# Tying the addition of each tile to a gather, and one-hots from a padded row of numbers

**Profile.** The page is one execution under the profiler, slowest core; times in us unless marked ns, Lnnn a source line. Parts: engine busy times, 40 slices in busy tenths (PEclk is TensorE's granted clock), DMA queues, the critical chain, the costliest instruction groups (busy, mean ns, idle before and its releaser), DMA issues.

```text
span 1108.4 us, 25044 instructions
## 1 busy us (share of the span) xinstructions
PE 973.4 (88%) x6713; PEld 860.6 (78%) x6713; DVE 748.1 (67%) x2588; ACT 527.0 (48%) x1137; POOL 828.6 (75%) x846
## 2 busy tenths in 40 slices
PE   2589999988989989889899899998898899988997
PEld 1379887877877778778788788787787787877887
DVE  6698876676666666766676667666666666676663
ACT  2566654444444445444444444444444444444441
POOL 7777777777777777777777777777777777777770
PEclk9889999999999999999999999999999999999999
DMA  5852333333333333333333333333333333333330
GB/s 169 295 169 55 92 107 111 109 112 108 108 108 108 108 111 106 112 112 107 107 111 112 106 112 109 106 107 110 109 110 108 106 112 108 108 108 109 109 107 27
DMA packets 62639, 124.92 MB, mean 113 GB/s; under 512 B 15828, under 2 KB 33838, under 8 KB 62494
## 3 DMA queue, kind: packets, MB, share of 16 engines
q0 software_dynamic: 38512, 103.28, 32.9%
q1 hardware_dynamic: 9950, 13.65, 3.7%
q10 hardware_dynamic: 14032, 6.35, 2.0%
HBM read 113.62 MB, written 9.60 MB: 111 GB/s over the span
## 4 chain that ended last, share of the span: by engine, by line
PE 41%; DMA 33%; POOL 14%; issue 7%; DVE 1%; SPq 1%; ACT 1%; POOLq 0%; ACTq 0%; DVEq 0%
DMA rows<-x_parts,src 31%; PE win_ps L948 21%; PE agg_ps L958 17%; POOL rows L457 14%; DMA x_in<-x 2%; PE win_ps L1035 1%; PE win_ps L984 1%; ACT ring L545 1%; SPq L414 1%; PE win_ps L941 0%; DMA w<-type_rest 0%; PE win_ps L921 0%; POOLq L456 0%; PE win_ps L983 0%; DMA raw<-x,src 0%
## 5 line engine op out<-in xcount | busy, mean ns | idle before, releaser
L457 POOL DMA_INDIRECT rows<-x_parts,src x746 | 737.7, 989 | 227.3 <-issue 117.6
L545 ACT COPY ring<-win_ps 128x451 f32 x831 | 464.9, 559 | 523.2 <-PE win_ps L948 509.3
L948 PE MATMUL win_ps<-hot,rows 128*128 128x480 f32 x1662 | 574.2, 431 | 93.7 <-DMA rows<-x_parts,src 83.4
L958 PEld LDWEIGHTS agg_ps<-ring,w 128*128 128x128 f32 x3936 | 552.1, 191 | 45.9 <-DVE ring L805 2.3
L958 PE MATMUL agg_ps<-ring,w 128*128 128x128 f32 x3936 | 560.9, 275 | 3.8 <-ACT agg_sb L564 2.0
L847 DVE TENSOR_TENSOR ring<-ring,win_ps 128x41 f32 x831 | 188.4, 227 | 326.5 <-ACT ring L545 321.9
L745 DVE TENSOR_SCALAR hot<-iota,key_f 128x480 fp32r<-128x480 f16 x831 | 402.1, 485 | 0.4 <-issue 0.2
L948 PEld LDWEIGHTS win_ps<-hot,rows 128*128 128x128 f32 x1662 | 255.4, 192 | 148.1 <-DMA rows<-x_parts,src 132.7
L463 POOL DMA_INDIRECT raw<-x,src x85 | 89.0, 1047 | 25.9 <-issue 22.6
L941 PEld LDWEIGHTS win_ps<-hot_node,hot_type 128*128 128x128 bf16 x831 | 81.4, 100 | 28.2 <-DVE hot_type L757 17.0
L941 PE MATMUL win_ps<-hot_node,hot_type 128*128 128x12 bf16 x831 | 85.6, 170 | 17.1 <-DVE hot_type L757 11.8
(11 more groups left out here) (85 smaller groups left out, 239.5 us busy)
## 6 DMA issues: line engine op xcount, KB each, us to landing
rows<-x_parts,src POOLq DMA_INDIRECT x746
x_parts<-x_out SPq DMA_DIRECT2D x12, 512.0 KB
x_in<-x SPq DMA_DIRECT2D x12, 256.0 KB
out<-out_sb ACTq DMA_DIRECT2D x48, 64.0 KB
x_blk<-x ACTq DMA_DIRECT2D x47, 64.0 KB
w<-relation_w SPq DMA_DIRECT2D x8, 320.0 KB
raw<-x,src POOLq DMA_INDIRECT x85
w<-dst_main SPq DMA_DIRECT2D x1, 415.0 KB
```

The costliest lines, as they stand in the source:

```text
L457: pool.indirect_dma_start(rows[0:n, k].rearrange("p c d -> p (c d)").bitcast(F32), None, x_parts, bass.IndirectOffsetOnAxis(ap=src[0:n, t: ...
L545: nc.scalar.copy(ring[:, :, bass.ds(start + 1, WIN - 1)], win_ps[bank_of(t)][:, :, 1:WIN]).then_inc(copied, 1)
L948: ins = nc.tensor.matmul(banks[bank_of(t)][:, 0:R * WIN], rows[:, k, part, :], hot[:, t % HOTS], start=False, stop=(part == PARTS - 1), sk ...
L958: ins = nc.tensor.matmul(agg_ps[:], w[:, r, :], ring[:, r, bass.ds(seg, BLOCK)], start=(r == 0), stop=(r == COLS - 1))
```

**Old kernel.**

| what | value |
|---|---|
| median of 3 runs | 1109.95 us (1108.78 to 1110.18) |
| profiled execution, its own time | 1110.22 us |
| span of its profile | 1108.4 us |
| TensorE (PE) busy | 973.4 us, 88% |
| GpSimd (POOL) busy | 828.6 us, 75% |
| VectorE (DVE) busy | 748.1 us, 67% |
| ScalarE (ACT) busy | 527.0 us, 48% |

**Computes.**

```python
seg = edge_dst.astype(jnp.int32) * r + edge_type.astype(jnp.int32)
S = jax.ops.segment_sum(h[edge_src], seg, num_segments=n * r).reshape(n, r, d)
cnt = jax.ops.segment_sum(jnp.ones(edge_src.shape, h.dtype), seg, num_segments=n * r).reshape(n, r)
agg = jnp.einsum('nrd,rdf->nf', S, relation_weights) + cnt @ rFeatures
h = agg * norm
h = jax.nn.relu(h + h @ loop_weight)
# in the caller: norm = max(in-degree, 1) ** -0.5
x = _layernorm(x + h, axis=-1)
```

**Patch.** VectorE's addition of tile t now waits until the instruction of gather t + 3 has ended on GpSimd (`engine_sem`, a signal at that end, not at the landing of the data), and the one-hot of tile t + 7 is made behind that addition instead of ahead of it. The one-hot reads its numbers as 15 runs of 32, each padded to 33, where it read 480 numbers in one run. TensorE now always waits for the one-hots of its pair of tiles.

```diff
 AHEAD = 7
+BEHIND = 3
+HOT_ROWS = 15
+HOT_RUN = R * WIN // HOT_ROWS
+assert HOT_ROWS % 2 and HOT_ROWS * HOT_RUN == R * WIN
...
+        iota_rows = sb("iota_rows", [P, HOT_ROWS, HOT_RUN + 1], FP16)
...
+        gather_issued = sem("gather_issued")
...
                     pool.indirect_dma_start(
                         rows[0:n, k].rearrange("p c d -> p (c d)").bitcast(F32), None, x_parts,
-                        bass.IndirectOffsetOnAxis(ap=src[0:n, t:t + 1], axis=0)).then_inc(gathered[k], 16)
+                        bass.IndirectOffsetOnAxis(ap=src[0:n, t:t + 1], axis=0), engine_sem=gather_issued).then_inc(
+                            gathered[k], 16)
...
             nc.vector.tensor_copy(iota[:], iota_i)
+            nc.vector.tensor_copy(iota_rows[:, :, 0:HOT_RUN], iota_i.rearrange("p (a b) -> p a b", a=HOT_ROWS))
...
             def one_hot(t, buffer):
-                nc.vector.tensor_scalar(hot[:, buffer], iota[:], key_f[:, column(t)], None, ALU.is_equal).then_inc(
-                    hot_ready, 1)
+                nc.vector.tensor_scalar(hot[:, buffer].rearrange("p (a b) -> p a b", a=HOT_ROWS), iota_rows[:, :, 0:HOT_RUN],
+                                        key_f[:, column(t)], None, ALU.is_equal).then_inc(hot_ready, 1)
...
-                        if known_less(t + AHEAD, USED):
-                            one_hot(t + AHEAD, (t + AHEAD) % HOTS)
...
                         a = ring[:, :, bass.ds(start, 1)]
+                        dve.wait_ge(gather_issued, min(t + BEHIND + 1, USED))
                         nc.vector.tensor_tensor(a, a, win_ps[bank_of(t)][:, :, 0:1], ALU.add).then_inc(added, 1)
+                        if known_less(t + AHEAD, USED):
+                            one_hot(t + AHEAD, (t + AHEAD) % HOTS)
...
-                    if len(before) < len(pair):
-                        pe.wait_ge(hot_ready, pair[-1] + 1)
+                    pe.wait_ge(hot_ready, pair[-1] + 1)
```

More of the change, by code:

```diff
@@ L463, in gather @@
                 pool.indirect_dma_start(
-                    raw[:, t % RAW], None, x, bass.IndirectOffsetOnAxis(ap=src[:, t:t + 1], axis=0)).then_inc(gathered[k], 16)
+                    raw[:, t % RAW], None, x, bass.IndirectOffsetOnAxis(ap=src[:, t:t + 1], axis=0),
+                    engine_sem=gather_issued).then_inc(gathered[k], 16)
             pool.wait_ge(first_src_loaded, 16)
```

**Outcome.** The kernel now needs 1.8% less time.

The changed kernel takes 1090.56 us (median of 8 runs, 1089.45 to 1092.12) against 1110.57 us for the kernel before (8 runs, 1108.16 to 1112.28): 20.0 us less, ratio 0.9821 with a 95% interval of 0.981 to 0.9833. The span of its profile is 1088.4 us.

A forecast was written before the change was run, and what follows sets the result against it. The prediction took GpSimd's gathers to bound the kernel. Of 32 us to go if every gather fell to the median, it took 27 us: 1110 - 27 = 1083 us, range 1072 to 1104.

The forecast's parts named there:

- same: Whole kernel: time unchanged by the change, chance 0.06, against faster 0.82 and slower 0.12.
- GpSimd sets the pace: Middle of the run, 300 to 1000 us: a gather every 1.29 us, 0.99 + 0.30 idle; GpSimd never rests, VectorE has slack.
- One-hots and gathers hold each other up: GpSimd and VectorE side by side: gathers take 989 ns in the mean against 946 median, one-hots 0.64 us against 0.46.
- an input whose rows do not touch: One-hot's input on VectorE: rows that do not touch were to take it off the contended path, at near 0.65 us.
- The one-hot, tied to the end of a gather, starts in the gap before the next: VectorE's one-hot: tied to a gather's end, it was to start in GpSimd's 0.30 us gap between gathers.
- Stretched gathers have a one-hot in their second half, or other VectorE work beside them: Gathers in the timeline before: the stretched ones, up to 1402 ns, were read as overlapped by such VectorE work.
- The one-hot near 0.65 us, off the contended path, 141 us more work for VectorE inside its idle time: VectorE: 831 x 0.17 = 141 us of added one-hot work, inside 326.5 us of idle time before additions.
- The mis-sized term: GpSimd's 746 gathers: 746 x 0.043 = 32 us if all fell to the median; 27 us taken, some stretch staying.
- the 85 first gathers: First gathers on GpSimd, 1047 ns each: expected to gain a few us.
- The rival, VectorE falling behind at the clears and releasing banks late: At the clears: 1.5 us lost in each of 49 blocks gives 1157 us, a smaller loss about 1125; slower 0.12.

**Why the prediction was right.**

The prediction was 1083 us with a range of 1072 to 1104; 1090.56 us lies in it, and the sign is right. The gain is 1.8%, or 20 us, where 2.4%, or 27 us, was forecast; if "faster" is counted from 2% on, this is the "same" that was given 0.06.

The main cause: the kernel runs at the pace of GpSimd's gathers, and one-hots on VectorE made those gathers longer; the change takes that away. The gathers' sum fell from 737.7 to 717.5 us, 20.2 us, and the time by 20.0 us. In all variants the time followed that sum within 2.3 us: with the 15 padded runs alone 718.7 us and a time 20.9 us less, with 16 runs 739.5 us and 0.5 us less, with the wait alone 711.0 us and 27.0 us less.

Step by step:

- GpSimd sets the pace: right. 0.99 us per gather and 0.30 us between gathers made the 1.29 us per tile; the 0.30 us stayed in every run, and each microsecond off the gathers came off the end.
- One-hots and gathers hold each other up: right, and the runs show how. With the numbers in 16 padded runs the one-hot took 485 ns, a gather 991 ns, and the kernel 1111.6 us against 1112.11; with 15 runs, nothing else changed, they were 705 ns, 963 ns and 1091.23 us. It is the fast form of the one-hot that conflicts with a gather, and 15 runs switch it off. The reason that the prediction gave for it, an input whose rows do not touch, is not enough: the rows of the 16 runs don't touch either. That it is the odd count is the likely reading; the length of a run (32 against 30) changed with it. The Trainium skill ("VectorE: DVE Perf Modes", "What auto-detection actually checks") says that a single-source operation with source and destination in SBUF uses both ports if their outermost counts are both even or equal. The trace agrees if the output, whose 15 runs touch, counts as one run of 480.
- The one-hot, tied to the end of a gather, starts in the gap before the next: half right. The wait puts it not into the 0.30 us gap but about 0.1 us behind the start of the next gather, and that is a place without conflict: in the kernel before, one-hots that began 0.06 us ahead of to 0.37 us behind a gather's start stretched none of 39 gathers. With the wait and the old fast one-hot the kernel took 1085.13 us. So form and wait are two cures for one ill; either alone gives at least the 20 us.
- Stretched gathers have a one-hot in their second half, or other VectorE work beside them: wrong for the gather that it was read from, the one at 602.02 us. The one-hot that stretched it had begun 0.07 us ahead of it, at 601.95: its end, 0.39 us behind the gather's start, less 0.13 us, accounts for 0.26 of the 0.27 us. The one at 602.65, in its second half, added nothing more. A start 0.39 to 0.47 us behind a gather's start cost it at most 0.1 us, one from 0.48 us on nothing, and one just ahead of it up to 0.25 us.
- The one-hot near 0.65 us, off the contended path, 141 us more work for VectorE inside its idle time: the size was somewhat low (705 ns, busy time up by 915.1 - 748.1 = 167 us), the conclusion right: 143 us of idle time remain in front of the additions, and GpSimd was not held up (227 us of idle time before its gathers, as before). The slow form brought nothing on top of the wait, though: the whole change takes 5.4 us more than the wait with the fast one-hot (medians, 1090.56 against 1085.13), for a reason told in the next item.
- The mis-sized term: 27 us off the gathers where 20 were measured. I left 5 of the 32 us for other VectorE work; 11.8 us stayed, 7.2 of them beside the merge of ring segments (one per block) and 3.3 beside the comparisons that make `hot_type`, the one-hots of the edge types (two per block). Both have two inputs in SBUF, and both stretch a gather that starts while they run, until their own end + 0.82 us: that fits 33 of 34 gathers that began during a merge and 77 of 80 that began during such a comparison, within 0.012 us. They could have been read before the change: there, the gathers that began during one or the other were longer by 5.2 and 5.3 us in all. In the changed kernel the merge started 0.36 to 0.39 us ahead of a gather in 24 of 48 blocks. Moving it behind the addition took its part from 7.2 to 0.7 us and the time to 1086.19 us. With the fast one-hot and the wait, the same merges cost 1.4 us without being moved. The "few us" that I expected from the 85 first gathers didn't come either (89.0 and 88.8 us).
- The rival, VectorE falling behind at the clears and releasing banks late, cost nothing that shows: GpSimd's idle time before gathers is 227 us in both.

On contention the Trainium skill ("SBUF — State Buffer", "Who interferes with whom") states that VectorE in a two-port mode contends with GpSimd, and with two SBUF inputs contends with GpSimd's reads, and that whoever issues first has the shared pair for the whole instruction. The runs agree on who conflicts. They differ on the last point: a fast one-hot that began up to 0.37 us inside a running gather ran its 0.46 us and the gather its 0.95 us, so neither blocked the other for a whole instruction.

What stays open: which accesses of the gather lie behind the two moments was not tried, no run moved the `hot_type` comparisons, and an odd number of runs was not tried apart from their length.

**What to carry to other kernels.**

When one engine issues at a fixed pace without rest, compare the mean of its instruction with the median: the difference times the count bounds what its neighbours can be taking from it (here 32 us, of which 26.7 came back at best). Sort that sum by neighbour before forecasting, because a change that moves one neighbour leaves the others. Then find the neighbour by the phase of its start, because an overlap alone proves nothing (most one-hots beside a gather did it no harm). Try the cheaper cure first: placing the fast operation where it does no harm beat making it slow, and doing both was worse than placing alone, here because the merges then fell just ahead of gathers (7.2 us against 1.4).

**What the runs showed of the hardware.**

- Two short moments of a 0.95 us gather conflicted with a fast one-hot. A one-hot begun 0.25 to 0.08 us before the gather, and so still running 0.13 us after its start, made the gather end 0.82 us behind the one-hot's end (12 of 13). One begun 0.39 to 0.47 us after the start made it longer by what the one-hot ran past 0.83 us (16 of 16), and one that started at 0.48 to 0.71 us was itself put off and ended at 1.18 us (55 of 55).
- A `tensor_scalar` of 480 elements took 0.46 us with one run or 16 padded runs on its input, and 0.70 us with 15 padded runs; the slow form stretched no gather at any phase (231 gathers, none longer than 0.946 us by more than 0.009).
- The merge, an operation with two SBUF inputs, stretched only gathers that started while it ran (34 gathers by 7.2 us in all; the other 36 beside a merge by nothing); the clearing copies, as long (0.65 us) but with one strided side and one input, stretched none (47 gathers in the changed kernel).
